# Attention probabilities divided before they are turned, one root for queries and keys, and norm roots on GpSimd, in a two-layer transformer stage on 8 cores

**Profile.** How to read it: one execution, slowest core, us unless ns; L and a number is a source line. 1 busy time by engine, 2 the same in 40 slices (tenths; PEclk the granted TensorE clock), 3 DMA queues, 4 the chain that set the end, 5 groups by cost and what they waited for, 6 DMA issues and landing times.

```text
span 197.0 us, 4666 instructions; the slowest of 8 cores (195.0 to 197.0 us)
## 1 busy us (share of the span) xinstructions
PE 182.1 (92%) x1594; PEld 153.4 (78%) x1594; DVE 166.4 (84%) x598; ACT 138.6 (70%) x369; POOL 5.1 (3%) x16
## 2 busy tenths in 40 slices
PE   7599979979989899989999996899999999999994
PEld 7265656657979674757798895789899999999993
DVE  2569999998799999999988998897899989997614
ACT  2237678897998598599898998776646534985640
POOL 0110000000000000000000000100020000000000
PEclk9759999999999999999999999999999999999999
DMA  5999998200000050101100000050000000000001
GB/s 111 280 311 300 271 369 270 64 0 3 2 0 3 0 213 19 39 3 30 27 3 0 3 0 2 0 213 3 0 5 2 0 3 2 3 0 0 0 3 53
DMA packets 5397, 12.86 MB, mean 65 GB/s; under 512 B 461, under 2 KB 3327, under 8 KB 4863
## 3 DMA queue, kind: packets, MB, share of 16 engines
q1 hardware_dynamic: 4799, 8.31, 14.5%
q0 software_dynamic: 432, 4.19, 6.1%
q10 hardware_dynamic: 144, 0.07, 0.2%
HBM read 11.24 MB, written 0.26 MB: 58 GB/s over the span
## 4 chain that ended last, share of the span: by engine, by line
PE 64%; DVE 23%; issue 6%; ACT 4%; DMA 2%; DVEq 0%; ACTq 0%
PE ps L927 53%; PE ps L930 6%; PE ps L934 4%; DVE qk_sum L719 3%; DVE bufC L616 2%; DVE ssq L755 2%; DMA x<-x 2%; DVE bufA L616 1%; DVE ge L784 1%; DVE bufB L616 1%; DVE stats L648 1%; DVE tables L616 1%; DVE newt L638 1%; ACT ge L542 1%; DVE xT L794 1%
## 5 line engine op out<-in xcount | busy, mean ns | idle before, releaser
L575 ACT ACTIVATE qkT<-ps,small 128x256 f32<-128x256 f32 x64 | 25.4, 475 | 13.5 <-PE ps L927 13.5
L927 PE MATMUL ps<-m_w,qkT 128*128 128x128 f32 x256 | 31.2, 276 | 0.0
L927 PEld LDWEIGHTS ps<-m_w,qkT 128*128 128x128 f32 x256 | 29.9, 192 | 0.2
L927 PE MATMUL ps<-wqkv,hT 128*128 128x512 f32 x48 | 26.5, 655 | 2.3 <-DVE hT L794 0.8
L517 ACT ACTIVATE bufB<-ps,ssq,q_factor 128x128 f32<-128x128 f32 x64 | 23.7, 469 | 0.9 <-DVE ssq L756 0.7
L927 PE MATMUL ps<-x_hi,m_w_hi 128*128 128x256 f32 x64 | 19.7, 308 | 0.0
L927 PE MATMUL ps<-x_lo,m_w_hi 128*128 128x256 f32 x64 | 18.0, 282 | 0.0
L927 PE MATMUL ps<-x_hi,m_w_lo 128*128 128x256 f32 x64 | 18.0, 282 | 0.0
L930 PE MATMUL ps<-ident,bufB 128*128 128x128 f32 x104 | 15.5, 277 | 0.5 <-ACT bufB L517 0.5
L438 ACT ACT_TABLE_LOAD x12 | 15.4, 1283 | 0.2
L927 PEld LDWEIGHTS ps<-wqkv,hT 128*128 128x128 f32 x48 | 8.4, 207 | 8.0 <-issue 7.0
(11 more groups left out here) (181 smaller groups left out, 404.6 us busy)
## 6 DMA issues: line engine op xcount, KB each, us to landing
m_w_hi<-in_m_w POOLq DMA_DIRECT2D x1, 2048.0 KB, 17.5
m_w<-in_m_w SPq DMA_DIRECT2D x1, 2048.0 KB, 20.3
m_w<-in_m_w POOLq DMA_DIRECT2D x2, 1024.0 KB, 6.4
vmix<-v SPq DMA_DIRECT2D x8, 130.0 KB, 2.8
wqkv<-in_wqkv SPq DMA_DIRECT2D x3, 256.0 KB, 5.6
wqkv<-in_wqkv SPq DMA_DIRECT2D x1, 768.0 KB, 16.1
w<-in_w SPq DMA_DIRECT2D x1, 682.0 KB, 20.1
tables<-in_tables SPq DMA_DIRECT2D x1, 512.0 KB, 6.5
```

Source lines behind the costliest of these rows:

```text
L575: last = nc.scalar.activation(hbuf[:, s, a % 2, 2 * t + i, :], bank[:, 1 - t, S * i:S * (i + 1)], ACT.Relu, bias=m_b1[:, a, 2 * t + i:2 * ...
L927: return nc.tensor.matmul(out, a, b, start=start, stop=stop, skip_group_check=shared)
```

**Timings so far.**

| | before |
|---|---|
| time, median of 3 | 197.94 us (197.76 to 198.50) |
| profiled execution, its own time | 198.88 us |
| its span (slowest core, core 2) | 197.0 us (the cores: 195.0 to 197.0) |
| PE busy | 182.1 us (92%) |
| DVE busy | 166.4 us (84%) |
| ACT busy | 138.6 us (70%) |
| POOL busy | 5.1 us (3%) |
| chain that ended last | PE 64%, DVE 23%, issue 6%, ACT 4%, DMA 2% |

**Computes.**

```python
q = l2norm(q) * qs                       # per head, QK_SCALE = 8.0
k = l2norm(k) * ksc
q, k = rotary_xpos(q, k)
...
bq = q.reshape(b, h, w, WINDOW, d) * QK_SCALE
...
sim = jnp.einsum('bhwid,bhwjd->bhwij', bq, bk)
...
attn = jax.nn.softmax(sim, axis=-1)
out = jnp.einsum('bhwij,bhwjd->bhwid', attn, bv)
...
x = x + o @ wo
h = shift_token(x)
mu = h.mean(-1, keepdims=True)
var = h.var(-1, keepdims=True)
h = (h - mu) / jnp.sqrt(var + 1e-05) * lg + lb
h = h @ w1 + b1
a, g = jnp.split(h, 2, axis=-1)
x = x + (a * jax.nn.gelu(g, approximate=False)) @ w2 + b2
```

**Modification.** Queries and keys get one `red` and one `rs` together, the factor 8 goes into the rotary tables, and the query factor is then the root itself. The sums of the probabilities come from `accum_out` of the exponential. A new VectorE beat `scale` divides the probabilities in SBUF before `turn_p`, and `pv` takes the values as the fixed operand, so that its output lies turned, in one bank for both halves of the heads; `mean` and `turn_o` go. The roots of all layer norms (`rsx`, `lnr`, `rsy`) are taken by GpSimd as a power of -0.5, without Ln, Exp and the Newton step. The order of the beats is new on all engines, `warm` uses another operand and there are more of them.

```diff
+            def root(out, x, guard, op):
+                link(nc.gpsimd.tensor_scalar(out, x, guard, None, op))
+                return nc.gpsimd.tensor_tensor(out, out, minus_half[:, 0:out.shape[-1]], ALU.pow)
...
+                if name == "lnr":
+                    pool.wait_ge(*after("DVE", s, "lnm", a, t))
+                    root(rstd[:, j:j + 1], meanvar[:, j, 1:2], 1e-5, ALU.add).then_inc(*done("Pool", s))
...
                 if name == "rs":
-                    act.wait_ge(*after("DVE", s, "red", a, t, k))
-                    n = heads_of(k)
-                    rsqrt(s, ssq[:, j, n], qk_n[:, j, n], scale=LN_SCALE, exp_bias=ln_root[:] if k else ln_root8[:])
+                    act.wait_ge(*after("DVE", s, "red", a, t))
+                    rsqrt(s, ssq[:, j], qk_n[:, j], scale=LN_SCALE, exp_bias=ln_root[:])
...
                             bank[:, 2 * t + h, i * P:(i + 1) * P], ACT.Exp,
-                            scale=q_factor[:, j, 2 * i + h:2 * i + h + 1],
-                            bias=ssq[:, j, 8 + 4 * h + i:9 + 4 * h + i])
+                            scale=ssq[:, j, 2 * i + h:2 * i + h + 1],
+                            bias=ssq[:, j, 8 + 4 * h + i:9 + 4 * h + i], accum_out=qk_n[:, j, 4 * h + i:4 * h + i + 1])
...
-                if name == "lnr":
-                    use(LN_EXP)
-                    act.wait_ge(*after("DVE", s, "lnm", a, t))
-                    rsqrt(s, rstd[:, j:j + 1], meanvar[:, j, 1:2], bias=eps[:], exp_bias=0.0)
...
             def normalise(s, js, src, dst):
-                r = slice(js[0], js[-1] + 1)
-                link(newton(rstd[:, r], meanvar[:, r, 1], newt[:, r, 0], plus=1e-5))
                 for j in js:
...
                 if name == "red":
-                    dve.wait_ge(*after("Activation", s, "sq", a, t, k))
-                    n = heads_of(k)
-                    link(nc.vector.tensor_reduce(qk_sum[:, j, n, 0], squares(j, k), AX_X, ALU.add))
-                    nc.vector.tensor_reduce(qk_n[:, j, n], qk_sum[:, j, n], AX_X, ALU.max).then_inc(*ready)
-                if name == "qfac":
-                    ...
-                    newton(ssq[:, j, n], qk_n[:, j, n], newt[:, j, n], factor=8.0, out=q_factor[:, j]).then_inc(*ready)
+                    dve.wait_ge(*after_all("Activation", s, ("sq", a, t, 0), ("sq", a, t, 1)))
+                    link(nc.vector.tensor_reduce(qk_sum[:, j, :, 0], bufA[:, j], AX_X, ALU.add))
+                    nc.vector.tensor_reduce(qk_n[:, j], qk_sum[:, j], AX_X, ALU.max).then_inc(*ready)
...
-                if name == "mean":
+                if name == "scale":
                     h = k
-                    dve.wait_ge(*after_all("PE", s, ("pv", a, t, h), ("turn_p", a, t, 0)))
-                    o = bank[:, 2 * t + h, 0:4 * (DIM_HEAD + 1)].rearrange("p (h n) -> p h n", n=DIM_HEAD + 1)
-                    rl = ssq[:, j, 4 * h:4 * h + 4]
-                    link(nc.vector.reciprocal(rl, o[:, :, DIM_HEAD]))
-                    vt(bufB[:, j, heads_of(0)].rearrange("p (a h) n -> p h a n", h=2)[:, h], o[:, :, 0:DIM_HEAD],
-                       rl.unsqueeze(2).to_broadcast([P, 4, DIM_HEAD]), ALU.mult).then_inc(*ready)
+                    dve.wait_ge(*after("Activation", s, "exp", a, t, h))
+                    rl = qk_n[:, j, 8 + 4 * h:12 + 4 * h]
+                    link(nc.vector.reciprocal(rl, qk_n[:, j, 4 * h:4 * h + 4]))
+                    p = bufB[:, j, heads_of(h)].rearrange("p a b -> p (a b)").rearrange("p (i n) -> p i n", n=P)
+                    vt(p, p, rl.unsqueeze(2).to_broadcast([P, 4, P]), ALU.mult).then_inc(*ready)
...
                 if name == "tab":
                     dve.wait_ge(loaded["tables"], 16)
+                    link(nc.vector.tensor_scalar(qk_scale[:, a, 0:DIM_HEAD], qk_scale[:, a, 0:DIM_HEAD], QK_SCALE, None, ALU.mult))
...
-            for _ in range(11):
+            for _ in range(13):
                 mm(ps[0][:, 3, 0:P], still[:], still[:])
...
                 if name == "warm":
-                    mm(ps[1][:, 2, 0:P], ident[:], ident[:]).then_inc(*ready)
+                    mm(ps[1][:, 2, 0:P], still[:], still[:]).then_inc(*ready)
...
                 if name == "pv":
...
                     for i in range(4):
                         for half in range(2):
-                            r = slice(64 * half, 64 * half + 64)
-                            values = vmix[:, s, 2 * i + h] if t == 1 and half == 0 else v[:, s, t, 2 * i + h]
-                            last = mm(bank[r, 2 * t + h, at], pT[:, 4 * h + i, r], values)
-                    last.then_inc(*ready)
-                if name == "turn_o":
-                    pe.wait_ge(*after_all("DVE", s, ("mean", a, t, 0), ("mean", a, t, 1)))
-                    for i in range(4):
-                        last = turn(bank[:, 2 * t, i * P:(i + 1) * P], bufB[:, j, 2 * i:2 * i + 2].rearrange("p h n -> p (h n)"))
+                            for h in range(2):
+                                values = vmix[:, s, 2 * i + h] if t == 1 and half == 0 else v[:, s, t, 2 * i + h]
+                                q = slice(64 * half, 64 * half + 64)
+                                last = mm(bank[rows_of(h), 2 * t, i * P + 64 * half:i * P + 64 * half + 64], values, pT[:, 4 * h + i, q])
                     last.then_inc(*ready)
```

More of the change, by code:

```diff
@@ L22 @@
 DEPTH, HEADS, DIM_HEAD, WINDOW = 2, 8, 64, 64
+QK_SCALE = 8.0
 INNER = HEADS * DIM_HEAD
@@ L73 @@
-        b.up.5.0 a.out.5 b.up.5.1 a.up.7.1 b.out.4 b.up.6.0 a.turn_w.0 a.up.7.0 b.out.5 b.up.6.1 a.turn_w.1 a.out.6 b.turn_w.0 b.up.7.0 b.turn_w.1 a.attend
-        b.out.6 b.attend b.up.7.1 a.out.7 b.attend_out a.attend_out b.out.7
+        b.warm.0 b.warm.1 b.warm.2 b.warm.3 a.turn_x a.qk.0.0.0 a.qk.0.0.1 b.warm.4 b.warm.5 b.warm.6 b.turn_x a.qk.0.1.0 a.qk.0.1.1 b.qk.0.0.0 b.qk.0.0.1
+        a.v.0.0 b.warm.7 b.fw_q b.warm.8 a.turn_c.0.0.1 b.warm.9 a.v.0.1 b.warm.10 a.turn_c.0.0.0 a.turn_s.0.0.1 b.warm.11 a.turn_s.0.0.0 a.turn_c.0.1.1
@@ new lines @@
+        a.turn_s.0.1.1 a.turn_c.0.1.0 b.warm.12 a.turn_s.0.1.0 a.sim.0.0 a.sim.0.1 b.qk.0.1.1 b.v.0.0 b.warm.13 b.qk.0.1.0 b.turn_c.0.0.1 b.turn_c.0.0.0
+        b.turn_s.0.0.1 b.turn_s.0.0.0 b.v.0.1 b.sim.0.0 a.turn_p.0.0.1 b.turn_c.0.1.0 b.turn_s.0.1.0 a.turn_p.0.0.0 a.turn_p.0.1.1 a.pv.0.0 a.turn_p.0.1.0
+        b.turn_c.0.1.1 b.turn_s.0.1.1 a.pv.0.1 b.sim.0.1 b.turn_p.0.0.1 a.fw_turn.0 a.wo.0.0 a.wo.0.1 b.turn_p.0.0.0 a.ln.0.0 b.fw_turn.0 a.fw_up.0 b.pv.0.0
+        a.ln.0.1 a.hn.0.0 b.turn_p.0.1.0 b.wo.0.0 a.gate.0.0.2 b.turn_p.0.1.1 b.fw_up.0 a.hn.0.1 b.ln.0.0 a.fw_down.0 a.gate.0.1.0 a.gate.0.1.2 a.gate.0.0.0
@@ new lines @@
+        a.gate.0.0.1 a.gate.0.1.1 b.pv.0.1 a.down.0.0.2 a.down.0.0.0 a.down.0.0.1 b.hn.0.0 b.fw_down.0 b.wo.0.1 a.qk.1.0.0 a.down.0.1.2 b.gate.0.0.2
+        a.down.0.1.0 a.down.0.1.1 a.qk.1.0.1 b.ln.0.1 b.gate.0.0.0 b.gate.0.0.1 a.qk.1.1.1 a.qk.1.1.0 b.down.0.0.2 b.down.0.0.0 b.down.0.0.1 a.v.1.0 b.hn.0.1
+        b.qk.1.0.1 b.gate.0.1.2 b.qk.1.0.0 b.gate.0.1.0 b.gate.0.1.1 a.turn_c.1.0.0 a.v.1.1 a.turn_c.1.0.1 a.turn_s.1.0.1 a.turn_s.1.0.0 a.turn_c.1.1.0
+        a.turn_s.1.1.0 b.down.0.1.2 a.sim.1.0 a.turn_c.1.1.1 b.down.0.1.0 a.turn_s.1.1.1 b.down.0.1.1 a.sim.1.1 b.v.1.0 b.qk.1.1.0 b.qk.1.1.1 b.turn_c.1.0.0
@@ new lines @@
+        a.turn_p.1.0.1 b.turn_s.1.0.0 a.turn_p.1.0.0 b.turn_c.1.0.1 b.turn_s.1.0.1 a.pv.1.0 b.sim.1.0 b.v.1.1 a.wo.1.0 b.turn_c.1.1.0 b.turn_s.1.1.0
+        b.turn_c.1.1.1 b.turn_s.1.1.1 a.turn_p.1.1.0 b.sim.1.1 a.turn_p.1.1.1 a.pv.1.1 a.fw_turn.1 a.ln.1.0 b.turn_p.1.0.0 b.turn_p.1.0.1 a.wo.1.1 a.hn.1.0
+        b.pv.1.0 b.turn_p.1.1.1 a.fw_up.1 a.gate.1.0.0 a.ln.1.1 b.wo.1.0 b.turn_p.1.1.0 a.gate.1.0.2 a.gate.1.0.1 b.ln.1.0 b.fw_turn.1 a.hn.1.1 b.pv.1.1
+        a.gate.1.1.2 a.fw_down.1 b.wo.1.1 a.gate.1.1.0 a.gate.1.1.1 b.ln.1.1 b.fw_up.1 b.hn.1.0 a.down.1.0.2 a.down.1.0.0 a.down.1.1.2 a.down.1.0.1
@@ new lines @@
+        a.down.1.1.0 b.gate.1.0.0 a.down.1.1.1 b.gate.1.0.1 b.hn.1.1 a.x1.0 a.x1.1 b.gate.1.0.2 b.fw_down.1 b.gate.1.1.2 a.y.0 a.y.1 b.gate.1.1.0 b.down.1.1.2
+        b.gate.1.1.1 a.project a.project_v a.project_g b.down.1.0.2 b.down.1.1.0 b.down.1.0.0 b.down.1.0.1 b.down.1.1.1 a.scores.1 a.scores.0 b.x1.1 a.up.0.1
+        a.up.0.0 b.x1.0 a.turn_comb a.up.1.1 a.up.1.0 b.y.1 a.out.0 b.y.0 a.expert_bias a.up.2.1 a.up.2.0 b.project b.project_g a.out.1 b.scores.0 b.project_v
+        a.up.3.0 b.up.0.0 b.scores.1 b.turn_comb a.up.3.1 b.up.0.1 a.out.2 b.expert_bias a.up.4.1 b.up.1.1 b.up.1.0 a.up.4.0 b.out.0 b.up.2.1 b.up.2.0 b.out.1
@@ L75 @@
+        a.up.5.1 b.up.3.1 a.out.3 b.out.2 b.up.3.0 a.up.5.0 b.up.4.1 b.up.4.0 b.out.3 b.up.5.1 a.out.4 b.up.6.1 a.up.6.0 a.up.6.1 b.out.4 b.up.5.0 a.turn_w.0
+        a.out.5 b.out.5 a.out.6 a.turn_w.1 b.up.6.0 a.up.7.1 a.up.7.0 b.up.7.0 a.attend b.turn_w.0 b.out.6 b.turn_w.1 b.up.7.1 b.attend a.attend_out a.out.7
+        b.attend_out b.out.7
     """,
     "DVE": """
```

(98 more changed lines are left out.)

92 lines of the change are left out of this document (15 added, 77 removed).

**Effect.** Change in run time: -2.8%.

The changed kernel takes 192.94 us (192.51 to 192.97, 4 runs) against 197.85 us (197.74 to 198.50, 4 runs) for the one before in the same comparison: a ratio of 0.972, 95% interval 0.968 to 0.976, so 4.9 us less. The forecast was 7.5 us less.

The account below looks back on a forecast made before the run. VectorE was taken to bound up to 43.4 us, TensorE to 110 us, and all three engines to 138.6 us. Terms of 3, 3 and 1.5 us made 7.5 us off 197.9: 190.5 us, range 186.5 to 195.5 us.

Parts of the forecast that it names:

- The forecast for the first stage: Up to 43.4 us, where waits run mostly through VectorE: some 3 us of VectorE's net 7 us less counts in full.
- the forecast's terms: VectorE: query factors 4.0 us, Newton steps of 12 norms 5.8 us and small reductions 1.4 us less; division 4.2 us more.
- TensorE's turns: Attention, behind the first stage: dropping eight second turnings of four blocks each, 32 turns or 3.5 us, gives 3 us.
- The sum behind the first stage: After the first stage: 3 us from TensorE's turns plus 1.5 us towards the experts.
- its table loads and roots: ScalarE, between 110 and 138.6 us: a norm root and a table load leave the chain, counted as only about 1.5 us.
- Off the chain for most of the time: ScalarE, whole kernel: mostly not in the chain of waits, so six dropped table loads, 7.7 us, count little.
- GpSimd's root: Layer norms: the root on GpSimd takes about as long as the Ln, Exp and Newton step it replaces.
- the slower way: Attention and norms: division waits 0.86 us per tile, GpSimd's power over 2 us per norm; about 200 us, slower chance 0.07.

**Why the direction was right and the gain too large.**

**The main cause.** The changed kernel takes 192.94 us against 197.85 us. Of these 4.9 us about 2.2 us are dropped work as such, TensorE's second turning and the norms' roots on ScalarE with their table loads and Newton steps. The rest came only with the new order of the beats and what else changed with it. All of it lies behind the first stage: from the first projection's addition to the experts' first matmul the kernel before takes 82.1 us and the changed one 77.0 us, 5.1 us less, and up to that addition nothing was gained.

Behind 50 us TensorE is nearly full (57.5 of the 60 us up to 110 us), and it lost the second turning of the attention's output (3.5 us of turns). With that work added again, without its waits, the changed kernel took 196.05 us, 3.1 us more. ScalarE lost six table changes, since the norm roots no longer stand between its Gelus: with six loads added again it took 196.27 us, 3.3 us more. The two don't simply add up to a gain of 6.4 us, because work pushed into a full order isn't the mirror of work taken out of another. In the kernel before, with its own order of beats, the same two were worth much less: the norm roots moved to GpSimd alone 1.3 us (ratio 0.993), three quarters of the turns cut alone about 1.3 us (0.9935, with a wide interval of 0.988 to 0.999), both together 2.2 us (0.989). In the stretch from the first projection to the experts, where the profiled cores agree to about 0.1 us in most runs, these are 0.7, 0.8 and 1.6 us of the 5.1 us. So about 2.7 us of the 4.9 us came only with the rest of the change: the new order of the beats on all engines, with the one root for queries and keys, the single product with the values and the last quarter of the turns. Which of these it is was not isolated; the old computation in a new order was not tried.

**The forecast for the first stage failed.** The step was: "Net: 7 us less, some 3 us of it in the first stage, where it counts in full." The first output of the attention's projection is added at 50.2 us in the changed kernel and at 49.9 us in the one before (core 5), at 49.3 and 49.2 us in the mean of the eight cores: nothing was gained. Over the whole kernel VectorE is busy 6.9 us less (166.4 to 159.5 us), close to the 7 us, though not by the forecast's terms alone: 14 roots of norms lost their Newton step and not 12, which had taken 6.8 us and not 5.8 us. In the first stage its busy time only fell from 41.4 to 40.0 us, and its idle time grew by as much, from 8.6 to 10.0 us.

The busy time fell so little because of the division. It used to come behind the product with the values, late, and four of its beats fell before 50 us, about 4 x (0.424 + 0.172) = 2.4 us. Now it comes ahead of the turning and six fall there, about 6 x (0.692 + 0.170) = 5.2 us. The extra 2.8 us take back most of what the query factor (2.0 us) and the merged sums (1.2 us) gave in this stage. But with half of the division left out this stage ended only 0.4 us (mean of the cores) to 0.7 us (slowest core) earlier, and the kernel took 192.30 us, so the division is a part and not the whole.

The idle time grew because the new order starts later. VectorE now waits 0.95 us for the first scores, which it did not before, and 2.3 us for GpSimd's first two roots, where it had waited 1.3 us for ScalarE's. The new order puts the second table, a first rotary product and the now doubled sum of squares ahead of VectorE's copy of the second stream's input. The chain of waits on core 5 shows it, first the kernel before:

```profile
12.39 0.43 DVE hT L675
...
12.85 0.70 DVE qk_sum L719
...
25.88 0.69 DVE ssq L755
```

and the changed one:

```profile
13.88 1.14 DVE qk_sum L713
...
15.26 0.44 DVE hT L670
...
15.83 5.84 PE ps L916 x18
...
28.49 0.70 DVE ssq L744
```

`hT` is that copy and `ssq` the first maximum over scores. In the changed kernel the turned input lies ready at 11.6 us, but the copy starts at 15.26 us, TensorE sits idle 2.56 us for it, and the chain then runs through TensorE and no longer through VectorE until the first scores. On the eight cores VectorE reads these at 27.7 us in the mean, against 25.2 us before; from there to the first projection it takes 21.7 us against 24.0 us. So this stage's attention did get about 2.3 us shorter, near the 3 us that were forecast, and the later start took it back. That the order of these beats is the cause is read from the traces; no run put the copy back in its place.

**TensorE's turns: right in the new kernel.** 3 us were forecast behind the first stage from eight turns in 0.87 us, and adding the 32 turns back cost 3.1 us. That the same work is worth a third to a half in the old order (0.8 of 2.3 us behind the first projection, about 1.3 of 2.6 us by the time) was not foreseen.

**The sum behind the first stage came out near for another reason.** The forecast had 3 + 1.5 = 4.5 us there and 5.1 us were measured from the first projection to the experts. But in the old order the two parts gave 1.6 us of it, so that the total is near is partly luck: the forecast had no term for the new order.

**ScalarE was mis-sized.** 1.5 us were counted for its table loads and roots. The six loads are worth 3.3 us in the new kernel, and loads and roots 1.3 us in the old one. "Off the chain for most of the time" was true of the chain that was read; where ScalarE does stand in it, two loads in a row between the copy of the attention's output and a Gelu put 2.6 us there at once. The Trainium skill, ScalarE: Activation LUTs, section Rules for kernel authors, tells authors to group functions by table set and do all of one before switching; the runs agree, 12 loads against 6 being 3.3 us here.

**GpSimd's root is as fast as the one it replaced: right.** From the end of the first norm's moments to the start of its use, the kernel before takes 5.28 to 6.52 us, 1.24 us, by this chain of waits (core 5):

```profile
5.36 0.30 ACT rstd L446
5.67 0.02 issue
5.69 0.21 ACT rstd L448
5.90 0.02 issue
5.92 0.17 DVE newt L638
6.10 0.02 issue
6.12 0.17 DVE newt L640
6.29 0.02 issue
6.32 0.17 DVE rstd L643
```

In the changed kernel the same norm takes from 4.75 to 5.92 us, 1.17 us. The second stream's norm takes 1.18 us before (9.02 to 10.20 us) and 1.14 us after (9.32 to 10.46 us), here in the chain:

```profile
9.39 0.24 POOL rstd L405
9.63 0.07 issue
9.70 0.73 POOL rstd L406
```

So the slower way, by roots over 2 us or a stall on the division, did not come.

**What was not foreseen at all, and didn't matter:** reading the sums of the exponential is an instruction of its own, 64 of them. With the sums left out the kernel took 192.83 us against 192.94 us, so they cost nothing that can be measured.

**What to carry to other kernels.**

In a kernel like this one, where every engine follows a fixed list, expect dropped work to be worth its length only on an engine that is full in that stage, and only if the lists are rebuilt around it: 16 us taken from ScalarE in the old order gave 1.3 us. Count an operation that grows in the stage it moves to, not over the kernel: VectorE's division was small in the sum over the kernel and took back most of the busy time saved in the first stage. After a reordering, look first at when the earliest results of each stream appear: here 2.4 us were lost before the first scores. To price a part, add its work back without its waits; putting the part back with its waits into an order made for another kernel cost 16 us and priced the stalls.
